# A transformer block on one core: attention reordered in half pairs, with the softmax division on GpSimd

**Trace summary.** The page is one execution under the profiler, slowest core; times in us unless marked ns, Lnnn a source line. Parts: engine busy times, 40 slices in busy tenths (PEclk is TensorE's granted clock), DMA queues, the critical chain, the costliest instruction groups (busy, mean ns, idle before and its releaser), DMA issues.

```text
span 662.0 us, 13633 instructions
## 1 busy us (share of the span) xinstructions
PE 626.4 (95%) x4578; PEld 375.4 (57%) x4578; DVE 517.2 (78%) x853; ACT 456.2 (69%) x1007; POOL 114.9 (17%) x112
## 2 busy tenths in 40 slices
PE   5888786999999999999999999999999999999996
PEld 4454343555555555555555555555555767777755
DVE  6898989888898888888888888888889456454542
ACT  3389764888788888878787887878788234434370
POOL 0003724121112112211121221112112110000000
PEclk9999977999999999999999999999999999999999
DMA  8900000000000000000000000000000300000000
GB/s 263 356 1 1 1 1 0 1 1 0 0 0 0 0 0 0 0 0 0 0 0 0 0 0 0 0 0 0 0 0 1 129 0 1 33 2 32 0 32 33
DMA packets 13765, 14.72 MB, mean 22 GB/s; under 512 B 2984, under 2 KB 12208, under 8 KB 13744
## 3 DMA queue, kind: packets, MB, share of 16 engines
q1 hardware_dynamic: 13744, 14.44, 6.6%
HBM read 12.34 MB, written 2.10 MB: 22 GB/s over the span
## 4 chain that ended last, share of the span: by engine, by line
PE 84%; DVE 7%; ACT 6%; issue 1%; DMA 1%; SPq 1%; ACTq 0%; DVEq 0%
PE ps_turn L887 18%; PE ps_vals L833 14%; PE ps_scores L877 13%; PE ps_proj L765 7%; PE ps_proj L767 7%; PE ps_proj L766 7%; PE ps_scores L766 4%; PE ps_scores L767 4%; PE ps_scores L765 4%; DVE wqkv L574 2%; PE ps_proj L919 2%; ACT r L458 2%; DVE neg_max L641 1%; DMA r<-in_L_cond_W_mod_dram 1%; PE ps_vals L767 1%
## 5 line engine op out<-in xcount | busy, mean ns | idle before, releaser
L458 ACT ACTIVATE r<-ps_scores,neg_max 128x512 f32<-128x512 f32 x256 | 174.0, 693 | 2.9 <-DVE neg_max L641 2.9
L650 DVE TENSOR_TENSOR r<-ps_turn,r 128x512 f16<-128x512 f32 x256 | 164.7, 685 | 8.4 <-ACT r L402 8.3
L641 DVE TENSOR_REDUCE neg_max<-ps_scores 128x2 f32<-128x1024 f32 x128 | 156.2, 1220 | 16.5 <-PE ps_scores L877 16.5
L402 ACT ACTIVATE r<-ps_turn 128x512 f16<-128x512 f32 x256 | 139.4, 599 | 31.5 <-PE ps_turn L887 29.3
L887 PE MATMUL ps_turn<-ident,r 128*128 128x128 f32 x1024 | 141.9, 282 | 8.2 <-DVE r L650 7.8
L887 PEld LDWEIGHTS ps_turn<-ident,r 128*128 128x128 f32 x1024 | 111.0, 142 | 63.7 <-issue 49.2
L877 PE MATMUL ps_scores<-r 64*128 64x512 f16 x768 | 105.8, 381 | 5.8 <-DVE wqkv L574 5.8
L833 PE MATMUL ps_vals<-r,v_hi 128*64 128x512 f16 x512 | 79.7, 391 | 1.8 <-DVE xnT_lo L580 1.8
L342 POOL TENSOR_TENSOR recip_rep<-recip,one 128x512 f32<-128x512 f32 x32 | 33.3, 1040 | 255.6 <-DVE recip L659 255.6
L877 PEld LDWEIGHTS ps_scores<-r 64*128 64x128 f16 x768 | 27.1, 94 | 72.3 <-issue 56.9
L591 DVE SCALAR_TENSOR_TENSOR r<-ps_proj,r 128x512 f16<-128x512 f32 x63 | 43.4, 689 | 19.2 <-ACT r L396 11.9
(11 more groups left out here) (123 smaller groups left out, 956.7 us busy)
## 6 DMA issues: line engine op xcount, KB each, us to landing
r<-in_L_cond_W_qkv_dram SPq DMA_DIRECT2D x2, 1152.0 KB, 11.4
r<-in_x_dram SPq DMA_DIRECT2D x4, 512.0 KB, 7.2
r<-in_L_cond_W_dram SPq DMA_DIRECT2D x2, 1024.0 KB, 13.9
wqkv<-in_x_dram SPq DMA_DIRECT2D x1, 2048.0 KB, 9.1
out_dram<-wqkv SPq DMA_DIRECT2D x8, 256.0 KB, 2.2
r<-in_L_cond_W_mod_dram SPq DMA_DIRECT2D x1, 1024.0 KB, 6.8
r<-in_L_cond_W_out_dram SPq DMA_DIRECT2D x1, 1024.0 KB, 13.8
r<-in_L_cond_W_qkv_dram SPq DMA_DIRECT2D x2, 384.0 KB, 5.4
```

Source lines behind the costliest of these rows:

```text
L402: nc.scalar.activation(probsT_hi[:, u, h, :, qt * P:(qt + 1) * P], ps_turn[:, h, :].rearrange("p (k q) -> p k q", k=KC), ACT.Copy).then_in ...
L458: e = nc.scalar.activation(probs[:, qt % 2, h, :], ps_scores[qt % 2][:, h, :], ACT.Exp, bias=neg_max[:, qt % 2, h:h + 1], accum_out=sums[: ...
L641: nc.vector.tensor_reduce(neg_max[:, qt % 2, :], ps_scores[qt % 2][:, :, :], AX.X, ALU.max, negate=True).then_inc(max_ready, 1)
L650: nc.vector.tensor_tensor(probsT_lo[:, tu, h, :, tq * P:(tq + 1) * P], ps_turn[:, h, :].rearrange("p (k q) -> p k q", k=KC), probsT_hi[:, ...
```

**Timings so far.**

| | before |
|---|---|
| median of 3 | 664.45 us (664.31 to 668.84) |
| profiled execution | 664.35 us, span 662.0 us, mean granted TensorE clock 0.987 |
| TensorE (PE) busy | 626.4 us, 95% |
| VectorE (DVE) busy | 517.2 us, 78% |
| ScalarE (ACT) busy | 456.2 us, 69% |
| GpSimd (POOL) busy | 114.9 us, 17% |

**Task.**

```python
# x (4, 512, 256), c (4, 256); 16 heads of 64; MLP 1024; all float32
mod = silu(c) @ W_mod + b_mod
sh_msa, sc_msa, g_msa, sh_mlp, sc_mlp, g_mlp = split(mod, 6)
h = layernorm(x) * (1 + sc_msa) + sh_msa
q, k, v = split(h @ W_qkv, 3)                    # each (4, 512, 16, 64)
attn = softmax(einsum('bqhd,bkhd->bhqk', q, k) * 64 ** -0.5)
o = einsum('bhqk,bkhd->bqhd', attn, v)
x = x + g_msa * (o @ W_out + b_out)
h = layernorm(x) * (1 + sc_mlp) + sh_mlp
out = x + g_mlp * (gelu(h @ W1 + b1) @ W2 + b2)
```

**Change tried.** The loop over a pair has two steps (half pairs) where it had four. In each, TensorE makes the scores of two quarters, then two quarters of an older pair's product with the values, then the two transposes and the projections: transpose, keys, transpose, queries in the first half; transpose, transpose, values in the second. GpSimd multiplies each quarter's probabilities (128x1024, float32) by the inverted sums before they are transposed, so `recip_rep`, its transposes and the final multiplication are gone; ScalarE copies the finished product to `o_f32` and GpSimd splits that. The probabilities have four buffers where they had two. The preparation of weights and later batches is spread over the first ten pairs, and the gate rows are made after the first scores. The projections' helper, the layout of staged buffers and the semaphores follow this; these parts are left out below, as are most removed lines of the `pair` functions, which stand above.

```diff
--- before.py
+++ after.py
...
+        o_f32 = sb("o_f32", [P, T], F32)
...
-        r3 = sb("r3", [P, 2, 2, T], F32)
+        r3 = sb("r3", [P, QT, 2, T], F32)
...
-        recip_rep = sb("recip_rep", [P, QT, 2, DH], F32)
-        o_norm = sb("o_norm", [P, 2, T], F32)
...
-        FIRST = 4
-        WQKV_HI_SLOTS = (1, 4, 7, 9, 11, 13)
-        WQKV_LO_SLOTS = (2, 6, 8, 10, 12, 14)
-        WREST_SLOTS = (6, 9, 12)
+        FIRST = 10
+        MOD_SPOTS = (2, 4, 5, 6, 7, 8)
+        WQKV_HI_SPOTS = (2, 8, 12, 17, 22, 27)
+        WQKV_LO_SPOTS = (4, 10, 14, 19, 24, 29)
+        WREST_SPOT = 3 * 2 * 4 + 2
...
+            def scale(s, qt):
+                pool.wait_ge(recip_ready, s + 1)
+                nc.gpsimd.tensor_tensor(probs[:, qt, :, :], probs[:, qt, :, :],
+                                        recip[:, qt, :].unsqueeze(2).to_broadcast([P, 2, T]),
+                                        ALU.mult).then_inc(probs_scaled, 1)
+            def split_outputs(n, first):
+                pool.wait_ge(o_copied, n + 1)
+                if first:
+                    pool.wait_ge(wqkv_lo_ready, min(2 * n + 1, PAIRS - 1))
+                nc.gpsimd.tensor_copy(o_hi_of[:, n, :], o_f32[:, :]).then_inc(o_hi_ready, 1)
+                pool.wait_ge(o_hi_ready, n + 1)
+                nc.gpsimd.tensor_tensor(o_lo_of[:, n, :], o_f32[:, :], o_hi_of[:, n, :],
+                                        ALU.subtract).then_inc(o_lo_ready, 1)
             def pair(j, u):
...
+                for hh in range(2):
+                    for x in range(2):
+                        if exists(j):
+                            scale(QT * j + 2 * hh + x, 2 * hh + x)
+                    if hh == 0 and exists(j, back=2):
+                        split_outputs(j - 2, isinstance(j, int) and j < FIRST)
+                    n = 2 * (j - 4) + hh if isinstance(j, int) else -1
+                    if 0 <= n < 12:
+                        wrest_part(n // 4, n % 4)
             over_pairs(pool, pair)
...
+            def exps(s, u, qt):
+                act.wait_ge(max_ready, s + 1)
+                for h in range(2):
+                    e = nc.scalar.activation(probs[:, qt, h, :], ps_scores[qt % 2][:, h, :], ACT.Exp,
+                                             bias=neg_max[:, qt % 2, h:h + 1], accum_out=sums[:, u, qt, h:h + 1])
+                e.then_inc(probs_ready, 1)
...
             def pair(j, u):
...
+                for hh in range(2):
+                    a = QT * j + 2 * hh
+                    early = isinstance(j, int) and j < FIRST
+                    spot = 3 * (2 * j + hh) if early else None
+                    turns = exists(j, back=1 - hh)
+                    tu, tq = (1 - u, 2) if hh == 0 else (u, 0)
+                    if early:
+                        start_part(spot)
+                    if exists(j):
+                        exps(a, u, 2 * hh)
+                    if turns:
+                        turn_part(a - 2, tu, tq)
+                    if hh == 0 and exists(j, ahead=1):
                         k_part(j + 1, 1 - u)
...
+                    if early:
+                        start_part(spot + 1)
+                    if exists(j):
+                        exps(a + 1, u, 2 * hh + 1)
+                    if hh == 0 and exists(j, back=2):
+                        act.wait_ge(vals_made, j - 1)
+                        if exists(j, back=3):
+                            act.wait_ge(o_lo_ready, j - 2)
+                        nc.scalar.activation(o_f32[:, :], ps_vals[:, :], ACT.Copy).then_inc(o_copied, 1)
+                    if turns:
+                        turn_part(a - 1, tu, tq + 1)
+                    if hh == 0 and exists(j, ahead=1):
                         q_part(j + 1, 1 - u)
...
+                    if hh == 1 and exists(j):
                         act.wait_ge(v_made, j + 1)
...
                         nc.scalar.activation(v_hi[:, 2 * u:2 * u + 2, :, :],
                                              ps_proj[:, :].rearrange("p (k w m) -> p k w m", k=2, w=2), ACT.Copy,
                                              scale=1 / WS).then_inc(v_hi_ready, 1)
...
+                    if early:
+                        start_part(spot + 2)
             over_pairs(act, pair)
...
+            def row_max(s, qt):
+                dve.wait_ge(scores_made, s + 1)
+                nc.vector.tensor_reduce(neg_max[:, qt % 2, :], ps_scores[qt % 2][:, :, :], AX.X, ALU.max,
+                                        negate=True).then_inc(max_ready, 1)
+            def reciprocals(s, u, qt):
+                dve.wait_ge(probs_ready, s + 1)
+                nc.vector.reciprocal(recip[:, qt, :], sums[:, u, qt, :]).then_inc(recip_ready, 1)
+            def turn_part(s, u, qt):
+                for h in range(2):
+                    dve.wait_ge(turn_hi_ready, 2 * s + h + 1)
+                    nc.vector.tensor_tensor(probsT_lo[:, u, h, :, qt * P:(qt + 1) * P],
+                                            ps_turn[:, h, :].rearrange("p (k q) -> p k q", k=KC),
+                                            probsT_hi[:, u, h, :, qt * P:(qt + 1) * P],
+                                            ALU.subtract).then_inc(turn_lo_ready, 1)
             def pair(j, u):
...
+                for hh in range(2):
+                    a = QT * j + 2 * hh
+                    early = isinstance(j, int) and j < FIRST
+                    spot = 3 * (2 * j + hh) if early else None
+                    turns = exists(j, back=1 - hh)
+                    tu, tq = (1 - u, 2) if hh == 0 else (u, 0)
+                    if early:
+                        start_part(spot)
                     if exists(j):
...
+                        row_max(a, 2 * hh)
+                        row_max(a + 1, 2 * hh + 1)
+                        reciprocals(a, u, 2 * hh)
+                    if turns:
+                        turn_part(a - 2, tu, tq)
+                    if hh == 0 and exists(j, ahead=1):
                         k_part(j + 1, 1 - u)
...
+                    if early:
+                        start_part(spot + 1)
+                    if exists(j):
+                        reciprocals(a + 1, u, 2 * hh + 1)
+                    if turns:
+                        turn_part(a - 1, tu, tq + 1)
+                    if hh == 0 and exists(j, ahead=1):
                         q_part(j + 1, 1 - u)
...
+                    if hh == 1 and exists(j):
                         dve.wait_ge(v_hi_ready, j + 1)
                         lo_of(v_lo[:, 2 * u:2 * u + 2, :, :], ps_proj[:, :].rearrange("p (k w m) -> p k w m", k=2, w=2), 1 / WS,
                               v_hi[:, 2 * u:2 * u + 2, :, :], v_lo_ready)
...
+                    if early:
+                        start_part(spot + 2)
+                    if isinstance(j, int) and j == NP + 1 and hh == 0:
...
+            def score(s, u, qt):
+                if qt >= 2:
+                    pe.wait_ge(probs_ready, s - 1)
+                for i, (q, k) in enumerate(((q_hi, k_hi), (q_hi, k_lo), (q_lo, k_hi))):
+                    for h in range(2):
+                        rows = slice(DH * h, DH * (h + 1))
+                        ins = nc.tensor.matmul(ps_scores[qt % 2][:, h, :], q[rows, u, qt * P:(qt + 1) * P],
+                                               k[rows, u, :], start=(i == 0), stop=(i == 2))
+                ins.then_inc(scores_made, 1)
+            def turn(s, qt, first):
+                pe.wait_ge(probs_scaled, s + 1)
+                for h in range(2):
+                    if first:
+                        pe.wait_ge(gates_read, B)
+                    else:
+                        pe.wait_ge(turn_lo_ready, 2 * s - 1 + h)
+                    for k in range(KC):
+                        ins = nc.tensor.transpose(ps_turn[:, h, k * P:(k + 1) * P],
+                                                  probs[:, qt, h, k * P:(k + 1) * P], ident[:, :])
+                    ins.then_inc(turned, 1)
             def pair(j, u):
...
+                for hh in range(2):
+                    a = QT * j + 2 * hh
+                    early = isinstance(j, int) and j < FIRST
+                    spot = 3 * (2 * j + hh) if early else None
+                    turns = exists(j, back=1 - hh)
+                    tq = 2 if hh == 0 else 0
                     if exists(j):
...
+                        if hh == 0:
                             pe.wait_ge(k_lo_ready, j + 1)
                             pe.wait_ge(q_lo_ready, j + 1)
...
                             if exists(j, back=1):
...
+                                pe.wait_ge(probs_ready, a - 1)
+                        score(a, u, 2 * hh)
+                        if hh == 0 and exists(j, back=1):
+                            pe.wait_ge(probs_ready, a)
+                        score(a + 1, u, 2 * hh + 1)
+                    if early:
+                        start_part(spot)
+                    if hh == 0 and exists(j, back=2):
```

(147 more changed lines are left out.)

110 lines of the change are left out of this document (24 added, 86 removed).

**Outcome.** The kernel now needs 10.8% more time.

The changed kernel takes 741.17 us (median of 4 runs, 735.82 to 741.34) where the kernel before takes 666.64 us in the same comparison: ratio 1.108, 95% interval 1.097 to 1.118. The profiled execution took 741.34 us, with a span of 739.5 us and a mean granted TensorE clock of 0.963.

What follows compares the result with a forecast made beforehand. TensorE's 14.0 us a pair plus 1.8 of stalls gives 15.8, less any grouping saving; with queue delays about 16.3, 1.7 more than before, times 32 is +54 us. Start about even: 715 us, range 678 to 752.

Steps and rivals of the forecast that it cites:

- its two stalls: TensorE waits in each pair: 1.2 us between transposes in the second half, some 0.6 us before queries in the first; 1.8 together.
- TensorE's own work: TensorE in steady attention: removing four transposes of the inverted sums saves 0.6 us a pair, leaving 14.0 if nothing stalls.
- The grouping: TensorE's work on quarters taken together: may save more than the removed transposes; no row prices it, so no size given.
- The stall between the transposes: Second half pair: the next transpose follows after 0.9 us, its buffer is free only after about 2.0; 1.2 us of stall.
- 0.69 until ScalarE starts: First step in freeing a transpose's buffer: 0.69 us from the transpose's beginning until ScalarE starts on it.
- The stall before the query projection: First half pair: TensorE's query projection waits for the keys' halves, some 0.6 us.
- The queues: ScalarE and VectorE orders: late second exponentials and row maxima delay the next half, bringing a pair to about 16.3 us.
- The clock: Risk on TensorE: with gaps it may be granted a lower clock, lengthening the time further; no size given.
- GpSimd: Scaling on GpSimd: some 2.3 us per 128x1024, other work about 11 us a pair; it fits and lies ahead of its reader.
- Start and end: Earlier start and spread preparation, outside steady attention: about even, with a few microseconds gained.
- The strongest way to the other side: Waits overlap, TensorE stays the bound at 14.0 us a pair or less: 640 to 645 us; faster by over 1% 0.10.

**Why the prediction was right, and where it was short.**

The changed kernel is slower, as forecast: 741.2 us where 715 was the likeliest and 752 the upper bound. The main cause of the measured outcome is the order in the in-order queues. It puts transposes that share one PSUM buffer too close together and ScalarE's exponentials directly behind VectorE's row maxima, so that TensorE, which had work all the time in steady attention before, is idle 2.15 us of every 17.03 us pair (14.57 us a pair before), and after the longer gap runs for a while at half clock in about one pair of three. With both parts of the order undone (value projection between the transposes, first transpose of a half pair ahead of the products with the values), and the scaling on GpSimd left in, 54.4 of the 74.5 us came back: 686.8 us. Part of the forecast's nearness is luck: of its two stalls one was too small and the other too large, 1.8 us together where the idle time is 2.15, and the clock was not in the sum.

- **TensorE's own work.** I forecast 14.0 us a pair, the old 14.6 less 0.6 for the removed transposes of the sums. Measured: 17.03 less 2.15 idle, less 0.5 for the lower clock, less two times 0.16 by which a transpose stretches while it waits for its second half (1.25 where 1.09 is unhindered) leaves 14.06. Right. The grouping, on which I put no price, saved next to nothing: two quarters' scores take 1.48 us (386.12 to 387.60), 0.74 each, and 0.75 in the kernel before.
- **The stall between the transposes.** I forecast 1.2 us, as the buffer is free only when high half and low half have been made of it, one behind the other, some 2.0 us after the transpose began. It was 1.9 us. The step that was mis-sized is "0.69 until ScalarE starts": ScalarE started the high halves 1.6 us after the first transpose (379.12 to 380.75), since it had just begun the exponentials, late, after waiting 2.1 us for their row maxima. Moving the value projection into the gap cut it to 0.6 us and the kernel to 711.4 us.
- **The stall before the query projection.** I forecast 0.6 us for the queries' projection, which waits until VectorE has made the keys' low half. The trace shows 0.22: too large as a stall of its own. The transpose that lies in between starts 0.18 us late and takes 0.16 longer, and with these it is 0.56 (worked out from 373.00, 373.40 and 374.87 us). With both parts of the order undone this stall is 1.1 us, TensorE's largest.
- **The queues.** I forecast 16.3 us for a pair, 0.5 more than TensorE's work and the two stalls, for the row maxima standing behind the low halves and ScalarE's second exponentials behind the key projection; how the 0.5 is made up was not written down. Pairs at full clock took 16.53 us. That the order of the queues costs time is shown by the order undone on top of the moved projection (16.06 to 15.01 us a pair, and ScalarE's wait for the maxima down from 48.0 to 2.4 us in 200 us), and by row maxima made 0.53 us shorter: 34.5 us less in the changed kernel (some 14 of it because the granted clock then stayed at 1.00, worked out from nine slow pairs at 1.5 us), nothing in the kernel before, where they lie beside TensorE's work.
- **The clock.** I named it as a risk and left it out of the sum. This is the largest single part of what the forecast lacked: behind the 1.9 us gap the granted clock falls to 0.50 (1.2 GHz), 0.54 on average over 3.6 us, in nine of the last 25 pairs. It costs 1.5 us there, some 14 us in all (worked out). Filling the gap with a projection that nobody needs gave 11.8 us back. "TensorE: Matmul & The Clock Gate" of the Trainium skill, section "What's actually happening", says that "the default state is throttled, and activity releases the throttle"; by that rule a gap can cost more than its length, and the trace agrees in the slow pairs (0.54 of the clock over 3.6 us behind 1.9 us of idleness), while in the other pairs gaps of the same length (1.83 us in a slow pair and in a fast one) cost no clock. What decides between them is not shown.
- **GpSimd.** I forecast about 2.3 us a scaling, ahead of its reader. It was 1.89 us, and with the scaling cut to 16 of 512 columns (most of the division left out) the kernel took 737.2 us, 0.5% less. Right. The Trainium skill's "GPSIMD Engine Reference", section "8. Key points", warns of contention with VectorE instructions in a 2-port mode or with two SBUF inputs. VectorE's low halves, which read one of their two inputs from PSUM, are not instructions with two SBUF inputs; they took 686 ns beside a busy GpSimd and 685 before, and no contention is seen.
- **Start and end.** I took them as about even, with a few microseconds gained. The first scores come 3.2 us earlier and the end, behind the last scores, takes 6.4 us more; what the end loses was not tried. By the sixth pair the changed kernel is 8.1 us behind, less than five pairs at 2.46 us more would make, so the start did gain about 4.
- **What remains.** With both parts of the order undone 20 us remain over the kernel before, 23.1 between the spans of the two traces. Of these, 11.7 us are there by the sixth pair (135.99 against 124.30 us), where the preparation lies and ScalarE still has the order of the changed kernel for two pairs; what causes them was not tried. Another 10.5 us come in the pairs behind it, 0.44 each (15.01 against 14.57), and 0.9 behind them. TensorE's wait of 1.1 us for the keys' low half accounts for the 0.44: 14.57 less the 0.6 of removed transposes, plus 1.1, is 15.07 (worked out, not tried).

The strongest way to the other side, TensorE still the bound at 14.0 us a pair and 640 to 645 us, did not come about: its work did shrink to 14.06 us, but the waits that the order brought were longer than what it saved.

**What to carry to other kernels.**

When an engine is full because every chain through the others is hidden beside its work, the order that hides them can be worth more than the work that a reorder removes: follow one buffer (write, high half, low half, next write) through the new order and count what lies between two of its writes. In an in-order queue, an instruction that must wait for another engine should not stand ahead of one whose input is already there. A shorter instruction saves time only in an order that waits for it: the same 0.53 us off a row maximum gave 34.5 us in one order, the clock's part included, and nothing in the other.

**What the runs showed of the hardware.**

Behind a 1.9 us gap in TensorE's work, with work 87% of the time around it, the granted clock fell to 0.50 (0.54 on average over 3.6 us), but only in about one pair of three, and not for the gap's length alone: behind a gap of 1.83 us the following transposes took 1.88 us in one pair (at 331.05) and 1.25 in another (at 365.60). In the kernels whose longest gap between 200 and 500 us was 1.5, 1.1 or 0.9 us it stayed at 1.00 there. So matmuls whose result is thrown away made the kernel faster, 729.4 against 741.2 us. GpSimd multiplied 128x1024 float32 values by a broadcast column in 1.89 us, less than twice its 1.16 us for a subtraction of two 128x512 tiles.
